# Starting the attention of batch 0 on first halves, six places for scores in each prologue turn, and stores of the heads outside the block's end

## The edit

`ORDERS` gives the order of half groups in each batch. Batch 0 takes the first halves of head groups 0 and 1, then their second halves, then the rest as before, and its selected tiles 4 to 7 are turned at steps 5 and 6 instead of 0 and 1 (`TURNS`). The last rounds of batch 0's selection are done by VectorE in the attention block (`finish_first`). In the prologue a turn has six places instead of four, the rounds are laid out more thinly (`FIRST_END` 1.05 to 1.2), and the places lie elsewhere between the projections. The scores of batch 1 in the prologue are weighed on ScalarE and not on GpSimd. The parts of the heads have two buffers (`room`, which the last block's inputs share), their stores are no longer waited for at the end of the block, and the bound rows of q_op are loaded in the prologue at turn 3, where the loads of the head groups now begin too. The schedules of the later batches are moved a little. No arithmetic is taken out.

```diff
-STEPS = [(hg, g, j) for hg in range(HG) for g in range(GROUPS) for j in range(4 * g + 4)]
+STANDARD = [(hg, g) for hg in range(HG) for g in range(GROUPS)]
+ORDERS = [[(0, 0), (1, 0), (0, 1), (1, 1)] + STANDARD[4:]] + [STANDARD] * (B - 1)
+STEPS = [[(hg, g, j) for hg, g in order for j in range(4 * g + 4)] for order in ORDERS]
+NTH = [{pair: n for n, pair in enumerate(order)} for order in ORDERS]
...
-TURNS = {0: (2, 3), 1: (4, 5)}
+TURNS = [{5: (2, 3), 6: (4, 5)}] + [{0: (2, 3), 1: (4, 5)}] * (B - 1)
...
+SELECT_IN = [(0.16, 1.07), (0.07, 1.03), (0.03, 0.99)]
+LEFT_NORM = 0
...
-    todo = [(done[k + 1] if k + 1 < NSTEP else 2.0, "norm", n) for n, k in enumerate(GROUP_END)]
-    todo += [(done[GROUP_END[n - 1] - 1] if n else -1.0, "max", n) for n in range(NGRP)]
-    todo += [(done[k], "turn", v) for k, v in NEXT_TURNS.items() if v == 0]
+    todo = [(DONE[b][min(k + 2, NSTEP)] + (0.02 if k + 1 == NSTEP else 0.0), "norm", n)
+            for n, k in enumerate(GROUP_END[b])]
+    todo += [(DONE[b][GROUP_END[b][n - 1]] if n else -1.0, "max", n) for n in range(NGRP)]
+    todo += [(DONE[b][k + 1], "turn", v) for k, v in NEXT_TURNS.items() if v == 0]
     for when, what, n in sorted(todo):
         p = max([x for x in range(PAIRS) if start[x] <= when], default=0)
         r = int(ROUNDS * max(when - start[p], 0) / (start[p + 1] - start[p]))
-        events.setdefault((p, min(ROUNDS, r)), []).append((what, n))
+        if b or n > (2 if what == "max" else LEFT_NORM) or what == "turn":
+            events.setdefault((p, min(ROUNDS, r)), []).append((what, n))
...
-SLOTS = 4
+SLOTS = 6
 FIRST = 1
-HEADS_FROM = 4
-FIRST_START, FIRST_END = 0.11, 1.05
+HEADS_FROM = 3
+FIRST_START, FIRST_END = 0.10, 1.2
...
+BEHIND_AT = [laid_out(b, BEHIND, *((0.03, 0.56) if b else (0.18, 0.57))) for b in range(B - 1)]
+AHEAD_AT = [laid_out(b, AHEAD, 0.66 if b else 0.70, 0.97) for b in range(B - 1)]
...
+SECOND_AT = {SLOTS * (2 * B - 1 - FIRST) + x: chunks
+             for x, chunks in enumerate((AHEAD[0:2], AHEAD[2:3], AHEAD[3:5], AHEAD[5:6], AHEAD[6:7], AHEAD[7:8]))}
...
-        if self.weighed_by_act(n):
-            act.wait_ge(self.s_relu, c + 1)
+        if self.weighed_by_act(n, c):
+            act.wait_ge(self.s_relu, NCHUNK * n + c + 1)
             for e in range(2):
                 r, h = self.relu[:, at + e, 0:wd], 2 * d + e
                 self.nc.scalar.activation(r, r, ACT.Copy,
-                                          scale=self.iw_all[:, i, h:h + 1]).then_inc(self.s_weighed, 1)
-    def weighed_by_act(self, n):
-        return n == 0
+                                          scale=self.iw_all[:, TILES * n + i, h:h + 1]).then_inc(self.s_weighed, 1)
+    def weighed_by_act(self, n, c):
+        return n == 0 or n == 1 and c in AHEAD
...
-                    pool.wait_ge(self.s_weighed, x + 1)
+                    pool.wait_ge(self.s_weighed, 2 * NCHUNK * n + x + 1)
                     if h > 1:
-                        pool.wait_ge(self.s_relu_used, x)
+                        pool.wait_ge(self.s_relu_used, 2 * NCHUNK * n + x)
...
-                sp.dma_start(dst, parts[:, a]).then_inc(s_st[0], 16)
+                sp.dma_start(dst, parts[:, n % 2, a]).then_inc(s_stored[n % 2], 16)
...
-                    sp.wait_ge(s_st[0], 16 * 2 * GROUPS)
+                    for e in range(2):
+                        sp.wait_ge(s_stored[e], 16 * 2)
                     sp.wait_ge(s_init, 2)
+                    sp.wait_ge(s_brow, 1)
+                    src = bound["row"][:].rearrange("o (n t) -> o n t", n=1).broadcast_to([1, HL * S // BANK, BANK])
+                    for r in range(2):
+                        for row in (KROWS, HALF + KROWS):
+                            sp.dma_start(q_op[row:row + 1, r].rearrange("o h (n t) -> o (h n) t", t=BANK), src)\
+                              .then_inc(s_bound, 16)
...
-            sp.wait_ge(s_st[0], 16 * 2 * NA)
-            sp.wait_ge(s_st[1], 16 * (NA - 2))
+            sp.wait_ge(s_st, 16 * (NA - 2))
+            sp.wait_ge(s_bound, 16 * BOUND_DMAS)
...
-            for p, r in FIRST_ROUNDS[-1]:
-                sel.select(dve, picks, 0, p, r)
...
-                    act.wait_ge(s_st[0], 16 * 2 * n)
+                if n >= 2:
+                    act.wait_ge(s_stored[n % 2], 16 * 2 * (n // 2))
                 act.wait_ge(s_rot, 2 * n + a + 1)
-                nc.scalar.copy(parts[:, a, 0], rot[:, a]).then_inc(s_hi, 1)
+                nc.scalar.copy(parts[:, n % 2, a, 0], rot[:, a]).then_inc(s_hi, 1)
...
+                fill(m, 0)
+                fill(m, 1)
                 if m < NA:
                     keep_index(m, 2)
                     keep_index(m, 3)
-                fill(m, 0)
+                fill(m, 2)
                 if m < NA:
                     keep_index(m, 4)
                 if m + 1 < NA:
                     turned(m + 1)
-                fill(m, 1)
+                fill(m, 3)
                 if m >= 2:
                     middle(m - 2, 0)
                     middle(m - 2, 1)
                 if m < NA:
                     values(m, 0)
+                fill(m, 4)
+                if m < NA:
                     values(m, 1)
-                fill(m, 2)
                 if m + 2 < NA:
                     normalise(m + 2)
-                fill(m, 3)
+                fill(m, 5)
...
+            def queries(n):
                 pe.wait_ge(s_v, 2 * n + 2)
                 product(n, "q", 1, 0)
                 product(n, "qs", 2, 0)
+            def keys(n):
...
+                    queries(m - 1)
+                fill(m, 0)
+                if m:
+                    keys(m - 1)
+                fill(m, 1)
                 if m < NA:
                     index_queries(m)
-                fill(m, 0)
+                fill(m, 2)
...
-                    value_phase(m)
+                    value_phase(m, (0,))
+                fill(m, 4)
+                if m < NA:
+                    value_phase(m, (1,))
                 if m == 0:
                     turn_products()
-                fill(m, 2)
-                fill(m, 3)
+                fill(m, 5)
...
-            src = bound["row"][:].rearrange("o (n t) -> o n t", n=1).broadcast_to([1, HL * S // BANK, BANK])
-            for r in range(2):
-                for row in (KROWS, HALF + KROWS):
-                    sp.dma_start(q_op[row:row + 1, r].rearrange("o h (n t) -> o (h n) t", t=BANK), src)\
-                      .then_inc(s_cl, 16)
             exact = sp.value_load(bound["exact"][0:1, 0:1], min_val=0, max_val=1)
-            sp.wait_ge(s_cl, 16 * BOUND_DMAS)
...
-                for hg in range(HG):
+                for n, (hg, g) in enumerate(ORDERS[b]):
                     if maxima:
-                        for g in range(GROUPS):
-                            load_maxima(b, hg, g)
-                    if index and hg == 2:
+                        load_maxima(b, hg, g)
+                    if index and (hg, g) == (2, 1):
                         next_index(b + 2)
-                    if hg + 2 < HG or more:
-                        sp.wait_ge(s_sc, NPAIR * b + (NPAIR // HG) * (hg + 1))
+                    if GROUP_END[b][n] == LAST_OF[b][hg] and (hg + 2 < HG or more):
+                        sp.wait_ge(s_sc, NPAIR * b + 2 * (LAST_OF[b][hg] + 1))
+                        if b + (hg + 2) // HG == B - 1 and hg == 2:
+                            for e in range(2):
+                                sp.wait_ge(s_stored[e], 16 * 2 * B)
...
+                    wait_turned(pe, b, NTURN - 1 if b else 1)
+                if n == 1 and b == 0:
                     wait_turned(pe, b, NTURN - 1)
...
-                    if k in TURNS:
-                        turn_selection(b, TURNS[k][0], NGRP * b)
+                    if k in TURNS[b]:
+                        turn_selection(b, TURNS[b][k][0], NGRP * b + int(b == 0))
                     weigh(b, k)
-                    if k in TURNS:
-                        turn_selection(b, TURNS[k][1], NGRP * b)
-                    if k - 1 in GROUP_END:
-                        turn_out(b, GROUP_END.index(k - 1))
+                    if k in TURNS[b]:
+                        turn_selection(b, TURNS[b][k][1], NGRP * b + int(b == 0))
+                    if k - 1 in GROUP_END[b]:
+                        turn_out(b, GROUP_END[b].index(k - 1))
...
+            def finish_first(exact_maxima):
+                if exact_maxima:
+                    maxima(0, 0)
+                left = FIRST_ROUNDS[-1]
+                for x, (p, r) in enumerate(left):
+                    if x + 1 == len(left):
+                        if exact_maxima:
+                            maxima(0, 1)
+                        normalise(0, 0)
+                    sel.select(dve, picks, 0, p, r)
+                for v in range(2, NTURN, 2):
+                    take_turned(0, v)
+                if exact_maxima:
+                    maxima(0, 2)
             def batch(b, exact_maxima):
```

(126 more changed lines are left out.)

63 lines of the change are left out of this document (29 added, 34 removed).

## The program it belongs to

```python
xn = layernorm(x)                                      # no weights
Q, K, V = (xn @ qkv_w.T) in 16 heads of 8;  Q, K = rope(Q), rope(K)
iq = (xn @ iq_w.T) in 4 heads of 64;  ik = xn @ ik_w.T;  iw = xn @ iw_w.T
index_scores = sum over h of relu(iq[h] @ ik.T) * iw[..., h]
masked = where(causal, -1e9, index_scores)
_, top_idx = top_k(masked, 64)
bias = where(chosen by top_idx, 0.0, -1e30)
attn = softmax(Q @ K.T / sqrt(8) + bias)               # per head
x = x + (attn @ V) @ wo_w.T
x = x + gelu(layernorm(x) @ w1 + b1) @ w2 + b2         # 128 -> 512 -> 128
```

## Where the time went without the edit

| | before |
|---|---|
| time, median of 3 runs | 719.22 us (718.94 to 722.42) |
| the profiled execution: its time, its span | 723.35 us, 721.6 us |
| PE (TensorE) busy | 602.5 us, 84% |
| DVE (VectorE) busy | 486.9 us, 67% |
| ACT (ScalarE) busy | 486.8 us, 67% |
| POOL (GpSimd) busy | 319.1 us, 44% |
| DVE, the two halves of a round (L330, L333) | 180.3 + 187.9 us |
| ACT, the exponents (L1315) | 268.4 us |

### One profiled run, no edit

The page is one execution under the profiler, slowest core; times in us unless marked ns, Lnnn a source line. Parts: engine busy times, 40 slices in busy tenths (PEclk is TensorE's granted clock), DMA queues, the critical chain, the costliest instruction groups (busy, mean ns, idle before and its releaser), DMA issues. The chain is left out here.

```text
span 721.6 us, 15829 instructions
## 1 busy us (share of the span) xinstructions
PE 602.5 (84%) x6060; PEld 244.6 (34%) x6060; DVE 486.9 (67%) x1144; ACT 486.8 (67%) x746; POOL 319.1 (44%) x411
## 2 busy tenths in 40 slices
PE   4888788670588988989898988998998898987997
PEld 2433334330223222233222323222223333334775
DVE  5846489969296989869689788698992333431511
ACT  4668886342387887878878877887887676763332
POOL 3558687598276734557663555765000000100100
PEclk9978699886599999999999999999999999998999
DMA  7002225741103073130317312213128314100111
GB/s 213 1 0 88 88 105 158 218 132 45 45 2 79 12 132 93 43 88 2 90 44 134 88 37 54 49 43 88 46 51 138 96 35 104 31 16 4 38 35 45
DMA packets 30688, 50.69 MB, mean 70 GB/s; under 512 B 2928, under 2 KB 22416, under 8 KB 27536
## 3 DMA queue, kind: packets, MB, share of 16 engines
q1 hardware_dynamic: 30608, 49.63, 27.0%
HBM read 36.47 MB, written 13.11 MB: 69 GB/s over the span
## 5 line engine op out<-in xcount | busy, mean ns | idle before, releaser
L1315 ACT ACTIVATE probs<-ps_s 128x1024 f32<-128x1024 f32 (+3 forms) x352 | 268.4, 817 | 44.6 <-PE ps_s L1186 43.0
L333 DVE MATCH_REPLACE8 index<-best,index 128x256 f32<-128x256 f32 (+7 forms) x256 | 187.9, 740 | 0.0
L330 DVE MAX8 best<-index 128x8 f32<-128x256 f32 (+7 forms) x256 | 180.3, 745 | 0.0
L1202 PE MATMUL ps_o<-probs,v_op 128*9 128x512 f32 (+3 forms) x1536 | 160.6, 490 | 5.3 <-ACT out_t L1322 4.8
L1182 PE MATMUL ps_s<-hidden_t,identb 64*64 64x512 bf16 (+3 forms) x1408 | 120.7, 341 | 32.5 <-ACT probs L1315 28.7
L250 PE MATMUL dots_ps<-idx 64*128 64x512 f32 (+3 forms) x384 | 95.3, 575 | 28.1 <-ACT relu L261 26.5
L1186 PE MATMUL ps_s<-q_op,k_op 51*64 51x512 bf16 (+3 forms) x1408 | 116.0, 326 | 0.0
L261 ACT ACTIVATE relu<-dots_ps 128x1024 f32<-128x1024 f32 (+3 forms) x96 | 77.9, 811 | 51.2 <-PE dots_ps L250 44.2
L309 POOL TENSOR_TENSOR index<-index,relu 128x512 f32<-128x512 f32 (+3 forms) x108 | 108.4, 1003 | 9.0
L1182 PEld LDWEIGHTS ps_s<-hidden_t,identb 64*64 64x64 bf16 x1408 | 40.7, 105 | 149.2 <-ACT probs L1315 89.0
L306 POOL TENSOR_SCALAR relu<-relu,iw_cur 128x512 f32<-128x512 f32 (+3 forms) x108 | 64.5, 597 | 54.2 <-POOLq L188 54.2
(11 more groups left out here) (106 smaller groups left out, 649.3 us busy)
## 6 DMA issues: line engine op xcount, KB each, us to landing
q_op<-q_parts SPq DMA_DIRECT2D x32, 192.0 KB
k_op<-k_parts SPq DMA_DIRECT2D x32, 192.0 KB
index_rows<-kept SPq DMA_DIRECT2D x6, 768.0 KB, 3.6
q_op<-q_parts SPq DMA_DIRECT2D x32, 128.0 KB
k_op<-k_parts SPq DMA_DIRECT2D x32, 128.0 KB
q_parts<-parts SPq DMA_DIRECT2D x8, 384.0 KB, 2.5
k_parts<-parts SPq DMA_DIRECT2D x8, 384.0 KB, 2.6
idx<-index_rows SPq DMA_DIRECT2D x6, 512.0 KB, 7.4
```

The costliest lines, as they stand in the source:

```text
L330: chain.mark(nc.vector.max(self.best[:, e], scores))
L333: chain.mark(nc.vector.match_replace(scores, self.best[:, e], scores, TAKEN))
L1202: last = nc.tensor.matmul(ps_o[VW * hl:VW * hl + DK + 1, t0 - BANK * g:BANK], v_op[:, b % 2, j, HL * hg + hl, :], probs[:, k % PB, hl, 0:w ...
L1315: nc.scalar.activation(probs[:, k % PB, 2 * p:2 * p + 2, 0:wd], pair_banks[(2 * k + p) % banks][:, :, 0:wd], ACT.Exp, scale=LOGIT_SCALE).t ...
```

## On the chip

The edit cost 2.3% of the run time.

The changed kernel takes 736.68 us (735.35 to 740.39, 4 runs); the kernel before, run beside it, 720.08 us (718.94 to 722.42). The ratio is 1.0228, with a 95% interval of 1.0192 to 1.0263. The profiled execution has a span of 734.8 us, against 721.6 us before: the two traces differ by 13.2 us, less than the medians, because the traced execution of the kernel before was a long one.

What follows compares the result with a forecast made beforehand. At the change VectorE (full) and GpSimd (8.49 of 10 us) bound the kernel, not TensorE. First logits 15 us earlier, less 6 us of waiting, plus 1 to 2 us from bound rows: about 10.5 us gained, 708.5 us, range 700 to 717.

Steps and rivals of the forecast that it cites:

- The attention starts earlier: End of prologue: attention starts before the selection has ended, first logits near 174 us, 15 us earlier.
- TensorE stands for the rest of the selection in batch 0: Batch 0, step 5: TensorE arrives about 12 us after the start, VectorE needs 18.7 us; TensorE stands some 6 us.
- About 10.5 us are left of it at the end of batch 0: Batch 0: 15 us less 6, and 1 to 2 us from bound rows, leave a gain of about 10.5 us.
- VectorE finishes batch 1's selection as the batch ends: Batch 0: VectorE, 99.57 of 120 us plus 18.7, nearly full, starts batch 1's part about 9 us earlier and finishes in time.
- the 18.7 us of moved rounds: Batch 0's selection: four rounds of 4.37 us and the 1.22 us behind them go into the attention block.
- Batches 1 to 3 keep their length: Later batches: batches 1 to 3 and the last block keep their length, no change in time.
- The way to the other side that I named: Batch 0: VectorE, at 118 of 120 us, answers late, TensorE waits in every group; 724 us, chance of slower 0.07.

## Review

### Why the prediction was wrong

The forecast was 708.5 us, and the kernel takes 736.68. The main cause is the windows in which the selection of the next batch is laid out. The change moved their ends from 0.955 of a batch to 1.07, 1.03 and 0.99. With all three ends back at 0.955 (and the starts of the second and third at 0) and everything else of the change kept, the kernel took 715.64 us, 21.0 us less; with the late windows alone in batches 1 and 2 of the old kernel it took 733.57 us, 13.0 us more than the 720.53 beside it.

The windows work through the order of VectorE's program. In each batch it has to divide eight turned outputs of TensorE (a normalise each) and to do the rounds of the next batch's selection, and the window fixes which rounds stand behind which normalise. Three rounds stood behind the seventh normalise; now six do in batch 0, and four in batches 1 and 2. A round on the last pair of tiles takes 4.37 us, and from the seventh normalise TensorE needs only 17 to 20 us until it asks for the finished selection (294.42 to 313.80 us in batch 0 before, 284.04 to 303.85 after). Three rounds, with what stands between them, took VectorE 15 to 16 us from there, four took 20 to 23 us. The seventh normalise itself could not simply stand later: TensorE asks for it one step after it has turned that output, when it turns the first rows of the next batch's selection.

**The attention starts earlier: right, and more than forecast.** The forecast was first logits near 174 us, 15 us earlier, from 8 us less of weighing on GpSimd and from stores that ScalarE no longer waits for. They came at 170.03 us, 18.96 earlier. GpSimd ended the prologue at 165.4 us instead of 180.8, 15.4 us earlier, after 115.90 us of work instead of 123.75, and ScalarE's 15.2 us of waits for stores are gone. But in the kernel before VectorE's last round had set the end, at 183.2 us, so the attention block began 17.4 us earlier (166.36 us instead of 183.80). The other 1.5 us lie between its start and the first logits; the forecast had 1 to 2 us there, for bound rows that are loaded ahead of it now, and no run tried that alone.

**TensorE stands for the rest of the selection in batch 0: right.** Forecast some 6 us, measured 5.62. TensorE came for it 14.5 us behind its first logits (forecast 12), and VectorE was ready after 20.1 us (forecast 18.7).

**About 10.5 us are left of it at the end of batch 0: the number is right, partly by luck.** The last output of batch 0 is turned at 300.02 us, 10.0 us earlier than before. But the start was 2.5 us better than the 15 and 1 to 2 us of the forecast together, and besides the wait of 5.62 us the batch lost 3.3 us that the forecast had at nothing. The two misses nearly cancel. No run shows what the 3.3 us are made of.

**VectorE finishes batch 1's selection as the batch ends: the step that failed.** The forecast put the 18.7 us of moved rounds on top of the 99.57 of 120 us that VectorE was busy, let it begin its part of batch 1 about 9 us earlier, and took it to work back to back from there. Neither holds. It began with batch 1 at 202.96 us, 3.8 us later than before (199.16), because a normalise now stands ahead of the first round, and it waited 6.01 us for that one. (Its work before that wait ended at 196.45 us, so even without the wait it would have begun 2.7 us earlier than before, not 9.)

And where a normalise stands too early VectorE stops for TensorE even though rounds are left. It stood 20.1 us so in batch 0 (the 6.01 among them), had two rounds left after the last normalise, and ended at 313.1 us, 2.9 us later than before, while TensorE asked for the selection at 303.85 us, 10 us earlier than before. So TensorE waited 9.29 us at the start of batch 1. Such waits of VectorE's are not new (14.1 us in the same 120 us of the kernel before); what is new is that the batch has no room left for them. With batch 0's window ending at 0.955 and nothing else put back, VectorE stood 12.1 us, TensorE's wait was gone, and the kernel took 727.28 us. The normalise ahead of the first round stood there in every variant of the changed kernel, so what it costs is not shown.

The Trainium skill, "PSUM — Partial Sum Buffer", section "Engine vs sequencer instructions", calls VectorE's queue strict FIFO; the trace agrees, with the 5.03 us before the reciprocal at 224.52 us while rounds lay ready behind it (their scores were made in the prologue).

**Batches 1 to 3 keep their length: failed too, and for the same reason.** This sentence passed over two pairs of numbers in the diff. The windows (0.07, 1.03) and (0.03, 0.99) let the selections of batches 2 and 3 end 4.42 and 3.52 us late, about the one round more that stands behind the seventh normalise. It was not handed on from batch 0: with only these two windows put back the kernel took 726.38 us, the 9.3 us at batch 1 still there and the others gone.

**A wait costs more than its length.** The three waits make 17.2 us (9.29 + 4.42 + 3.52), and from batch 0's end to batch 3's the kernel lost 23.7 us (-10.0 to +13.7). Behind each wait TensorE is slow for a while: eight transposes take 1.03 us where they take 0.62 without the wait. The granted clock (PEclk, the number behind POOL's) shows it, in the changed kernel during the first wait, behind it, and once it is over:

```profile
306.00:313.00 7.00, 0.00 (x0) 0.00 (x0) 7.00 (x11) 0.00 (x0) 0.00 (x0) 0.50 0.47 111
313.00:316.00 3.00, 2.86 (x17) 0.96 (x18) 0.84 (x3) 0.00 (x0) 0.00 (x0) 0.50 0.02 3
...
319.00:322.00 3.00, 2.83 (x39) 0.86 (x31) 1.68 (x8) 1.53 (x4) 0.00 (x0) 1.00 0.00 0
```

In the kernel before it is 1.00 throughout from 280 to 320 us. From the turn to the first turned output of batch 1 it took 13.75 us (313.14 to 326.89) instead of 12.30 (313.80 to 326.10). The Trainium skill, "TensorE: Matmul & The Clock Gate", section "Part 1: The HAM clock gate", has two clocks, 1.2 GHz after idleness and 2.4 GHz when busy; the 0.50 and 1.00 agree with that. In batches 2 and 3 the same stretch is 1.7 and 1.3 us longer than before. That makes 4.4 us behind the three waits; some 2 us of the 23.7 are left, spread over the steps, and I did not track them down.

**The way to the other side that I named** was a VectorE so full that it answers late in every group, and 724 us. It gave the right sign and the wrong mechanism: between 200 and 280 us VectorE was busy for only 65.1 of 80 us. In batches 0 to 2 TensorE waited for no normalise; VectorE waited for TensorE's outputs.

The rest of the change, without its windows, is worth 0.55% (ratio 0.9945, interval 0.9916 to 0.9974), about 5 us by the medians. The profiled execution of that kernel was 11 us shorter in span than that of the kernel before, but it was the fastest of ten that lie between 712.36 and 718.71 us. Which part of the change gives the gain was not tried alone.

### What to carry to other kernels

Read the scheduling constants of a diff like code: where an engine works through two kinds of work in one fixed order, ask of each stretch both whether the work fits and where the engine will stand for the other one. Count what the plan leaves behind the last operation that waits: rounds that stand behind it cannot be done before it, however fast the engine is. Spread work that somebody needs at 1.0 of a batch so that it ends before, and let the waiting operations come later rather than earlier where nobody needs their results soon (here TensorE asks for the first six normalises of a batch only as it turns the next group's output, four to eight steps later, but for the seventh one step later). Busy time that fits is a necessary condition, and idle time in front of an engine that will be needed last is the row to look for.

### What the runs showed of the hardware

The effect of a wait on TensorE's speed is larger than its size suggests. A wait of 3.52 us was enough to make the next eight transposes take 1.01 us, about as slow as after 9.29 us (1.03), while the 0.84 us waits that stand in the kernel anyway (for the exponents of a step) leave them at 0.61 to 0.62. The waits of 4.46 and 4.42 us, in two different kernels, had the same effect (1.01 and 1.04 us). How soon it passes does not follow the length of the wait: the second eight transposes took 1.03 us behind the wait of 4.42 us and 0.68 behind the one of 3.52, and in the other kernel 0.85 us behind 4.46 and 1.03 behind 3.53.
